# ScalarE takes a head's first exponentials ahead of the query copies and splits its table leaves; in the experts the table parts move one expert later and the wide select comes in two pieces

## The chip, the cores and the metric

The kernel runs on 8 cores of one Trainium2 chip, one launch. The time is that of the slowest core, in microseconds on the device. Five engines of a core matter here: TensorE (PE; its weight loads are listed apart as PEld), VectorE (DVE), ScalarE (ACT), GpSimd (POOL) and SyncE (SP), which issues most transfers. Each engine takes its instructions in the order of its program; semaphores join them.

## The reference

Two transformer layers on an input of 4 x 512 x 256, in float32. Layer 0: multi-head latent attention (16 heads of 128), then a mixture of 7 routed experts, two taken per token, and one shared expert. Layer 1: a second latent attention (16 heads), then a gated feed-forward whose weights are looked up in a table of 16 values. The parts that the change lies beside:

```python
# experts (layer 0); the shared expert has the same form
u  = jnp.einsum('nh,ehi->eni', xt, Wup) + bup[:, None, :]
g  = jax.nn.silu(jnp.einsum('eni,eij->enj', u, Wgate) + bgate[:, None, :]) * u
eo = jnp.einsum('enj,ejh->enh', g, Wdown) + bdown[:, None, :]
out = jnp.einsum('ne,enh->nh', probs, eo)
# feed-forward of layer 1: lut has 16 values, the index matrices are 688 x 256
w = lut[idx]
y = jnp.einsum('bsh,oh->bso', x, w)
```

## The kernel before

In the experts each core works on 512 positions. A core takes layer 0 (heads to about 157 us of the profile, experts 157 to 252), closes it (`between`, to 284), runs the heads of layer 1 (284 to 357) and the feed-forward (`finish`, 357 to 379). Matmuls in float32 are made of three products: each operand is split into a high part (ACT copies it, rounded) and a low part (POOL or DVE subtracts the high part from the whole).

**The table.** The weights of `finish` are made beside the other stages, in 15 chunks of 288 columns; chunks 6 to 8 lie beside the experts, 9 to 14 beside the heads of layer 1. A chunk takes:

- `lut_prepare` (DVE, L305): the index's bits, five short instructions.
- eight leaves, the table's 16 values taken in pairs by the lowest bit: `lut_leaves` (POOL, L324), and in layer 1 four of them by `lut_leaves_scalar` (ACT, L333).
- `lut_select` (DVE, L347), a tree of predicated copies over the eight leaves: the wide first level (`FIRST_LEVEL`, 128x1152), in layer 0's heads already taken in halves (`FIRST_LEFT`, `FIRST_RIGHT`, 128x576), then `LATER_LEVELS` (128x576 and 128x288).
- `lut_high` (ACT, L352, with the transfer of an index for two chunks later), `lut_low` (POOL, L360).

There is one buffer of leaves. So the leaves of a chunk wait for the `lut_low` of the one before (`lut.lo`), the selects for all eight leaves, `lut_high` for the end of the tree: a chain from chunk to chunk over three engines.

**The experts** (`experts`, L1197) run over e = 0 to 8, and each engine's program is a loop written by hand. `chunk_of` there is {0: 6, 2: 7, 4: 8}, so two experts share a chunk. In order, in the pass of e:

- DVE: `up_low(e)` writes UL (L1423), `glu(e-1)` writes G (L1447), `scale(e)` writes UP (L1438), `glu_low(e-1)` writes GL (L1452), then the later levels (e-2), `lut_prepare` (e), the wide select (e-1).
- ACT: `up_high(e)` writes UH (L1372), `high("up", e+2)` (L1366), `silu(e-1)` (L1379, tile all_gate), `high("gate", e+1)`, `glu_high(e-1)` (GH, L1385), `high("down", e)`, then `lut_high` (e-2).
- POOL: the low weights `low("up", e+2)`, `low("gate", e+1)`, `low("down", e)` (all L1276), each behind its high half of ACT, then `lut_low` (e-2) and the leaves (e).
- PE: `up(e)`, `gating(e-1)`, `down(e-2)`.

**The heads of layer 1** (`heads`, L728) run over 16 heads in 8 pairs p; chunks 9 to 14 belong to pairs 1 to 6. ACT takes for head h the exponentials of its first rows (`exps(h, 0)`, 128x256), for an even head the copies of the next pair's queries ahead of them (`queries`, QE and QO, L974 and L975), then the copies of turned probabilities of head h-2 (L989), `exps(h, 1)` (128x512), and after an odd head's the four leaves. DVE takes the inverse of a head's sums (L1077) when both exponentials are through, and the maxima (L1070) that the next exponentials wait for; the wide select of pair p-1 stands in the even head of pair p.

## Time and profile before

| | us |
|---|---|
| three runs | 382.75, 385.99, 386.34; median 385.99 |
| profiled execution: its own time | 381.42 |
| profiled execution: span of the slowest core (core 6) | 379.4 |
| spans of the eight cores | 376.3 to 379.4 |

| engine | busy us | share of the span |
|---|---|---|
| PE | 323.1 | 85% |
| DVE | 277.7 | 73% |
| ACT | 222.2 | 59% |
| POOL | 171.9 | 45% |

The span is that of the instructions of one core; the execution's own time holds 2.0 us more around it. The shares are means over stages with different limits, so that PE's 85% says little on a stage in which PE waits for another engine. The rows of the trace further down are from core 6.

### The profile page before, as it was taken

The numbers are of one execution on the slowest core, as the hardware profiler recorded it, in microseconds if no ns is written. First come the engines' busy times: TensorE is split into PE (matmuls) and PEld (weight loads), VectorE is DVE, ScalarE is ACT, GpSimd is POOL, SyncE is SP. The second block draws the span as 40 slices with busy tenths as digits, with TensorE's granted clock in tenths as the row PEclk, the third lists the DMA queues.
The fourth block names the chain that finished last, engine by engine and source line by source line (L and its number), as shares of the span: only waits on it lengthen the run. The fifth ranks groups of instructions, "written<-read, shape, count | busy, mean of one in ns | idle before, by whom it ended". The sixth has DMA issues, their size and how long they took to land. (4 is left out here: it accounts for less than half of the span.)

```text
span 379.4 us, 5851 instructions; the slowest of 8 cores (376.3 to 379.4 us)
## 1 busy us (share of the span) xinstructions
PE 323.1 (85%) x1772; PEld 230.9 (61%) x1772; DVE 277.7 (73%) x605; ACT 222.2 (59%) x569; POOL 171.9 (45%) x190
## 2 busy tenths in 40 slices
PE   5788989988979778699999698697988988887696
PEld 3565656645546444487677576475765656654596
DVE  2788988889787965105888979767876788887441
ACT  3745586575756565506547281655665888887530
POOL 1047335868777752334969695200200244444200
PEclk9989999999999898899999899999989999999999
DMA  7721130330501101061482646224300011110000
GB/s 173 207 71 31 39 108 14 91 110 5 194 18 44 40 6 44 9 219 29 141 250 97 188 106 130 86 71 145 119 3 0 16 30 31 32 31 15 15 0 29
DMA packets 16982, 28.32 MB, mean 75 GB/s; under 512 B 3156, under 2 KB 9520, under 8 KB 16824
## 3 DMA queue, kind: packets, MB, share of 16 engines
q1 hardware_dynamic: 15080, 26.04, 23.7%
q10 hardware_dynamic: 1872, 1.92, 1.8%
q8 instruction: 14, 0.23, 0.2%
q14 instruction: 16, 0.13, 0.1%
HBM read 27.63 MB, written 0.32 MB: 74 GB/s over the span
## 5 line engine op out<-in xcount | busy, mean ns | idle before, releaser
L324 POOL TENSOR_SCALAR all_lut_leaf<-all_lut_bit,all_lut_steps,all_lut_table 128x288 f32<-128x288 int32 x96 | 60.4, 648 | 30.5 <-issue 21.8
L347 DVE COPY_PREDICATED all_lut_leaf<-all_lut_bits,all_lut_leaf 128x576 f32<-128x576 uint8 (+2 forms) x50 | 52.1, 1052 | 9.9 <-POOL all_lut_leaf L324 5.4
L980 ACT ACTIVATE hd_probs<-hd_s_ps,hd_negmax 128x128 f32<-128x128 f32 (+1 forms) x64 | 33.1, 525 | 29.7 <-DVE hd_negmax L1070 29.3
L989 ACT ACTIVATE hd_probsT<-hd_t_ps 128x128 f32<-128x128 f32 (+1 forms) x64 | 24.8, 426 | 16.1 <-PE hd_t_ps L914 16.1
L360 POOL TENSOR_TENSOR all_lut_weights_lo<-all_lut_leaf,all_lut_weights_hi 128x288 fp32r<-128x288 f32 x15 | 12.3, 822 | 47.8 <-ACT all_lut_weights_hi L352 47.8
L1070 DVE TENSOR_REDUCE hd_negmax<-hd_s_ps 128x1 f32<-128x128 f32 (+1 forms) x64 | 27.2, 478 | 4.6 <-PE hd_s_ps L892 4.4
L914 PE MATMUL hd_t_ps<-all_identity,hd_probs 128*128 128x128 f32 x160 | 24.3, 283 | 5.9 <-ACT hd_probsT L989 5.9
L890 PE MATMUL hd_s_ps<-at0i_KO,hd_QO 128*128 128x128 f32 (+3 forms) x64 | 23.1, 471 | 4.2 <-ACT hd_probs L980 4.2
L914 PEld LDWEIGHTS hd_t_ps<-all_identity,hd_probs 128*128 128x128 f32 x160 | 18.0, 145 | 14.1 <-ACT hd_probs L980 8.2
L1423 DVE SCALAR_TENSOR_TENSOR moe_UL<-moe_up_ps,moe_b_up,moe_UH 128x512 fp32r<-128x512 f32 x16 | 11.2, 740 | 19.9 <-ACT moe_UH L1372 19.9
L1164 POOL TENSOR_TENSOR head_outputs<-head_outputs_unsplit,head_outputs 128x512 fp32r<-128x512 f32 (+1 forms) x14 | 17.2, 1228 | 18.4 <-ACT head_outputs L995 18.0
L890 PE MATMUL hd_s_ps<-at0i_KE,hd_QE 128*128 128x128 f32 (+3 forms) x64 | 23.5, 478 | 2.2 <-DVE folded L420 1.6
L922 PE MATMUL hd_o_ps<-hd_probsT,at0i_V 128*64 128x512 f32 (+3 forms) x128 | 20.6, 468 | 1.4 <-ACT hd_probsT L989 1.4
L1385 ACT ACTIVATE moe_GH<-moe_G 128x512 fp32r<-128x512 f32 x16 | 9.7, 632 | 19.2 <-DVE moe_G L1447 19.1
L82 PE MATMUL moe_down_ps<-moe_GH,moe_hi_down 128*128 128x512 f32 x32 | 13.8, 430 | 6.1 <-DVE moe_GL L1452 6.1
L1276 POOL TENSOR_TENSOR moe_lo_up<-at_moe_raw_up,moe_hi_up 128x512 fp32r<-128x512 f32 x8 | 11.3, 1410 | 15.9 <-ACT moe_hi_up L1366 15.9
L922 PEld LDWEIGHTS hd_o_ps<-hd_probsT,at0i_V 128*64 128x64 f32 x128 | 9.0, 144 | 13.6 <-issue 10.7
L352 ACT ACTIVATE all_lut_weights_hi<-all_lut_leaf 128x288 fp32r<-128x288 f32 x15 | 6.7, 444 | 18.0 <-DVE all_lut_leaf L347 18.0
L1447 DVE TENSOR_TENSOR moe_G<-moe_UP,all_gate 128x512 f32<-128x512 f32 x16 | 17.0, 1104 | 0.1
L914 PE MATMUL moe_up_ps<-all_identity,hd_probs 128*128 128x128 f32 x96 | 16.0, 277 | 1.1 <-DVE hd_probs L1086 1.1
L1160 POOL TENSOR_TENSOR hd_QE<-all_gate,hd_RS 64x512 f32<-64x512 f32 x7 | 10.7, 1525 | 11.3 <-DVE hd_RS L1052 10.2
L989 ACT ACTIVATE probsT<-moe_up_ps 128x256 f32<-128x256 f32 (+1 forms) x32 | 14.5, 480 | 2.0 <-PE moe_up_ps L914 1.4
(333 smaller groups left out, 1013.8 us busy)
## 6 DMA issues: line engine op xcount, KB each, us to landing
weights_to_fold<-in_fold SPq DMA_DIRECT2D x8, 640.0 KB, 5.1
at0i_stage_fold<-in_fold SPq DMA_DIRECT2D x8, 448.0 KB, 4.7
at_moe_raw_up<-in_w_up SPq DMA_DIRECT2D x8, 256.0 KB, 4.4
at_moe_raw_gate<-in_w_gate SPq DMA_DIRECT2D x8, 256.0 KB, 4.7
at_moe_raw_down<-in_w_down SPq DMA_DIRECT2D x8, 256.0 KB, 5.2
all_lut_index<-in_index ACTq DMA_DIRECT2D x13, 144.0 KB, 3.2
head_outputs_unsplit<-inv_sums SPq DMA_DIRECT2D x14, 128.0 KB, 3.0
at0i_stage_plain<-in_plain SPq DMA_DIRECT2D x8, 192.0 KB, 4.2
```

The costliest lines, as they stand in the source:

```text
L82: nc.tensor.matmul(out, w_hi, x_hi, start=first, stop=False)
L324: nc.gpsimd.tensor_scalar(g["leaf"][:, i, :], g["bit0"][:], g["steps"][:, i:i + 1], g["table"][:, 2 * i:2 * i + 1], ALU.mult, ALU.add).the ...
L347: nc.vector.copy_predicated(at[:, part, 0, :], mask, at[:, part, gap, :]).then_inc(lut.level_done, width // 2 if level == 1 else 1)
L360: nc.gpsimd.tensor_tensor(g["LL"][:, cols], g["leaf"][:, 0, :], plain(g["LH"][:, cols]), ALU.subtract).then_inc(lut.lo, 1)
L890: nc.tensor.matmul(out, q[:, p % 2, i * P:(i + 1) * P], kk[:, p % st.kbuf, 0:SEES[i] * P], start=True, stop=False)
L914: mm = nc.tensor.transpose(t_ps[i % 2][:, j * P:(j + 1) * P], PR[:, h % BACK, starts[i] + j, :], ident[:])
L922: mm = nc.tensor.matmul(o_ps[e * LAT:(e + 1) * LAT, FIRST[j] * P:NQ], st.V[:, j, :], PT[:, e, j, FIRST[j] * P:NQ], start=j == 0, stop=j == ...
L980: nc.scalar.activation(PR[:, h % BACK, starts[i]:starts[i + 1], :], score(h, i).rearrange("p (j n) -> p j n", j=SEES[i]), ACT.Exp, bias=NM ...
L989: nc.scalar.activation(PT[:, h % 2, 0:SEES[i], i * P:(i + 1) * P], t_ps[i % 2][:, 0:SEES[i] * P].rearrange("p (j n) -> p j n", j=SEES[i]), ...
L1070: nc.vector.tensor_reduce(NM[:, h % BACK, i:i + 1], score(h, i), AX.X, ALU.max, negate=True).then_inc(s.max_done, 1)
L1164: nc.gpsimd.tensor_tensor(st.outs.lo[:, p, :], scaled(p), plain(st.outs.hi[:, p, :]), ALU.subtract).then_inc(s.o_lo, 1)
L1447: V.tensor_tensor(G[:, m, :], UP[:, m, :], SG[:, m, :], ALU.mult).then_inc(s.glu_done, 1)
```

## The change

In the heads of layer 1 ACT takes `exps(h, 0)` ahead of the query copies, and the last two of its four leaves move from the end of the odd head to the next even head, behind the query copies. In the experts POOL's leaves move from the end of a pass to behind the `low("up")` of the next, `lut_low` from the end of a pass to behind the `low("up")` of the next; ACT's `lut_high` moves from the end of a pass to the next one, between `up_high` and `high("up")`; on DVE the left half of the wide select stays where the whole one was, and the right half goes with the later levels, one pass on.

```diff
@@ heads, scalar
             for i in range(TILES - 2):
                 exps(h, i)
+            if layer == 1:
+                exps(h, 0)
             if e == 0 and p + 1 < PAIRS:
                 queries(p + 1)
-            exps(h, TILES - 2)
+            if layer == 0:
+                exps(h, TILES - 2)
+            if layer == 1 and e == 0 and p - 1 in chunk_of:
+                lut_leaves_scalar(nc, act, g, lut, chunk_of[p - 1], range(LUT_HALF - 2, LUT_HALF))
             if e == 0 and p >= 3:
                 out_high(p - 3)
...
             if e == 1 and p in chunk_of and POOL_LEAVES < LUT_HALF:
-                lut_leaves_scalar(nc, act, g, lut, chunk_of[p], range(POOL_LEAVES, LUT_HALF))
+                lut_leaves_scalar(nc, act, g, lut, chunk_of[p], range(POOL_LEAVES, LUT_HALF - 2 * layer))
@@ experts, gpsimd
             for e in range(EXPERTS):
                 if e + 2 < EXPERTS:
                     low("up", e + 2)
+                if e - 3 in chunk_of:
+                    lut_low(nc, pool, g, lut, chunk_of[e - 3])
+                if e - 1 in chunk_of:
+                    lut_leaves(nc, pool, g, lut, chunk_of[e - 1])
                 if e >= 1 and e + 1 < EXPERTS:
                     low("gate", e + 1)
                 low("down", e)
-                if e - 2 in chunk_of:
-                    lut_low(nc, pool, g, lut, chunk_of[e - 2])
-                if e in chunk_of:
-                    lut_leaves(nc, pool, g, lut, chunk_of[e])
@@ experts, scalar
                 if e < EXPERTS:
                     up_high(e)
+                if e - 3 in chunk_of:
+                    lut_high(nc, act, a, g, lut, chunk_of[e - 3])
                 if e + 2 < EXPERTS:
                     high("up", e + 2)
...
                 if e < EXPERTS:
                     high("down", e)
-                if e - 2 in chunk_of:
-                    lut_high(nc, act, a, g, lut, chunk_of[e - 2])
@@ experts, vector
                 if e - 2 in chunk_of:
-                    lut_select(nc, dve, g, lut, chunk_of[e - 2], LATER_LEVELS)
+                    lut_select(nc, dve, g, lut, chunk_of[e - 2], (FIRST_RIGHT,) + LATER_LEVELS)
                 if e in chunk_of:
                     lut_prepare(nc, dve, g, lut, chunk_of[e])
                 if e - 1 in chunk_of:
-                    lut_select(nc, dve, g, lut, chunk_of[e - 1], FIRST_LEVEL)
+                    lut_select(nc, dve, g, lut, chunk_of[e - 1], (FIRST_LEFT,))
```

The orders below are those of the programs, with lines of before (the lines of after are 5 higher in the experts). On POOL in the experts, from the last low weights ahead of chunk 6's leaves to the first behind chunk 7's (moe_lo_* are the low weights), before:

```order
L1276 TENSOR_TENSOR moe_lo_down<-at_moe_raw_down,moe_hi_down 128x512
L324 TENSOR_SCALAR all_lut_leaf<-all_lut_bit,all_lut_steps,all_lut_table 128x288 x8
L1276 TENSOR_TENSOR moe_lo_up<-at_moe_raw_up,moe_hi_up 128x512
L1276 TENSOR_TENSOR moe_lo_gate<-at_moe_raw_gate,moe_hi_gate 128x512
L1276 TENSOR_TENSOR moe_lo_down<-at_moe_raw_down,moe_hi_down 128x512
L1276 TENSOR_TENSOR moe_lo_up<-at_moe_raw_up,moe_hi_up 128x512
L1276 TENSOR_TENSOR moe_lo_gate<-at_moe_raw_gate,moe_hi_gate 128x512
L1276 TENSOR_TENSOR moe_lo_down<-at_moe_raw_down,moe_hi_down 128x512
L360 TENSOR_TENSOR all_lut_weights_lo<-all_lut_leaf,all_lut_weights_hi 128x288
L324 TENSOR_SCALAR all_lut_leaf<-all_lut_bit,all_lut_steps,all_lut_table 128x288 x8
L1276 TENSOR_TENSOR moe_lo_up<-at_moe_raw_up,moe_hi_up 128x512
```

and the same stretch of POOL with the change:

```order
L1281 TENSOR_TENSOR moe_lo_down<-at_moe_raw_down,moe_hi_down 128x512
L1281 TENSOR_TENSOR moe_lo_up<-at_moe_raw_up,moe_hi_up 128x512
L324 TENSOR_SCALAR all_lut_leaf<-all_lut_bit,all_lut_steps,all_lut_table 128x288 x8
L1281 TENSOR_TENSOR moe_lo_gate<-at_moe_raw_gate,moe_hi_gate 128x512
L1281 TENSOR_TENSOR moe_lo_down<-at_moe_raw_down,moe_hi_down 128x512
L1281 TENSOR_TENSOR moe_lo_up<-at_moe_raw_up,moe_hi_up 128x512
L1281 TENSOR_TENSOR moe_lo_gate<-at_moe_raw_gate,moe_hi_gate 128x512
L1281 TENSOR_TENSOR moe_lo_down<-at_moe_raw_down,moe_hi_down 128x512
L1281 TENSOR_TENSOR moe_lo_up<-at_moe_raw_up,moe_hi_up 128x512
L360 TENSOR_TENSOR all_lut_weights_lo<-all_lut_leaf,all_lut_weights_hi 128x288
L324 TENSOR_SCALAR all_lut_leaf<-all_lut_bit,all_lut_steps,all_lut_table 128x288 x8
```

One `low("up")` has come ahead of each `lut_low` and each run of leaves. On ACT in the experts, around chunk 6's `lut_high` (L352), before:

```order
L1385 ACTIVATE moe_GH<-moe_G 128x512 x2
L1366 ACTIVATE moe_hi_down<-at_moe_raw_down 128x512
L352 ACTIVATE all_lut_weights_hi<-all_lut_leaf 128x288
L302 DMA all_lut_index<-in_index 128x288
L1372 ACTIVATE moe_UH<-moe_up_ps,moe_b_up 128x512 x2
L1366 ACTIVATE moe_hi_up<-at_moe_raw_up 128x512
L1379 ACTIVATE all_gate<-moe_gate_ps,moe_b_gate 128x512 x2
```

and with the change:

```order
L1390 ACTIVATE moe_GH<-moe_G 128x512 x2
L1371 ACTIVATE moe_hi_down<-at_moe_raw_down 128x512
L1377 ACTIVATE moe_UH<-moe_up_ps,moe_b_up 128x512 x2
L352 ACTIVATE all_lut_weights_hi<-all_lut_leaf 128x288
L302 DMA all_lut_index<-in_index 128x288
L1371 ACTIVATE moe_hi_up<-at_moe_raw_up 128x512
L1384 ACTIVATE all_gate<-moe_gate_ps,moe_b_gate 128x512 x2
```

The two UH have passed `lut_high`; the high half of the up weights still stands behind it. On ACT in the heads of layer 1, from an odd head's second exponentials to the next even head's (hd_probs from moe_down_ps are the 128x512, from moe_gate_ps the 128x256 ones), before:

```order
L980 ACTIVATE hd_probs,hd_sums<-moe_down_ps,hd_negmax 128x512
L333 ACTIVATE all_lut_leaf<-all_lut_bit,all_lut_table,all_lut_steps 128x288 x4
L974 ACTIVATE hd_QE<-moe_up_ps 64x256
L975 ACTIVATE hd_QO<-moe_up_ps 64x256
L980 ACTIVATE hd_probs,hd_sums<-moe_gate_ps,hd_negmax 128x256
L995 ACTIVATE head_outputs_54<-head_outputs_unsplit 128x256
L989 ACTIVATE probsT_57<-moe_up_ps 128x2x128
L989 ACTIVATE probsT_57<-moe_up_ps 128x4x128
L980 ACTIVATE hd_probs,hd_sums<-moe_down_ps,hd_negmax 128x512
```

and with the change:

```order
L980 ACTIVATE hd_probs,hd_sums<-moe_down_ps,hd_negmax 128x512
L333 ACTIVATE all_lut_leaf<-all_lut_bit,all_lut_table,all_lut_steps 128x288 x2
L980 ACTIVATE hd_probs,hd_sums<-moe_gate_ps,hd_negmax 128x256
L974 ACTIVATE hd_QE<-moe_up_ps 64x256
L975 ACTIVATE hd_QO<-moe_up_ps 64x256
L333 ACTIVATE all_lut_leaf<-all_lut_bit,all_lut_table,all_lut_steps 128x288 x2
L995 ACTIVATE head_outputs_54<-head_outputs_unsplit 128x256
L989 ACTIVATE probsT_57<-moe_up_ps 128x2x128
L989 ACTIVATE probsT_57<-moe_up_ps 128x4x128
L980 ACTIVATE hd_probs,hd_sums<-moe_down_ps,hd_negmax 128x512
```

The first exponentials of the even head have passed two leaves and the query copies; the instructions between the two second exponentials are the same ones.

## Rows read from the trace of the kernel before

**Rows 1.** Windows, core 6: us, then PE, PEld, DVE, ACT, POOL busy (xinstructions), PEclk, DMA, GB/s

```profile
200.00:220.00 20.00, 16.80 (x66) 13.03 (x65) 17.82 (x25) 10.54 (x20) 16.72 (x16) 0.91 0.53 138
```

**Rows 2.** Timeline, DVE in the experts: start, us, operation, count, [idle before <-releaser]

```profile
195.70 1.32 DVE L347 COPY_PREDICATED all_lut_leaf<-all_lut_bits,all_lut_leaf 128x576 f32<-128x576 uint8 x2
...
198.80 1.41 DVE L1423 SCALAR_TENSOR_TENSOR moe_UL<-moe_up_ps,moe_b_up,moe_UH 128x512 fp32r<-128x512 f32 x2 [1.05 <-ACT moe_UH L1372]
200.13 1.35 DVE L1447 TENSOR_TENSOR moe_G<-moe_UP,all_gate 128x512 f32<-128x512 f32 x2
...
205.17 2.50 DVE L347 COPY_PREDICATED all_lut_leaf<-all_lut_bits,all_lut_leaf 128x1152 f32<-128x1152 uint8 x1 [1.03 <-issue]
...
208.87 3.44 DVE L1447 TENSOR_TENSOR moe_G<-moe_UP,all_gate 128x512 f32<-128x512 f32 x2
...
213.67 2.31 DVE L1452 TENSOR_TENSOR moe_GL<-moe_G,moe_GH 128x512 fp32r<-128x512 f32 x2
215.90 1.31 DVE L347 COPY_PREDICATED all_lut_leaf<-all_lut_bits,all_lut_leaf 128x576 f32<-128x576 uint8 x2
```

**Rows 3.** Timeline, POOL in the experts

```profile
197.58 0.84 POOL L360 TENSOR_TENSOR all_lut_weights_lo<-all_lut_leaf,all_lut_weights_hi 128x288 fp32r<-128x288 f32 x1 [2.95 <-ACT all_lut_weights_hi L352]
198.63 6.45 POOL L324 TENSOR_SCALAR all_lut_leaf<-all_lut_bit,all_lut_steps,all_lut_table 128x288 f32<-128x288 int32 x8 [0.20 <-POOL all_lut_weights_lo L360]
205.04 1.30 POOL L1276 TENSOR_TENSOR moe_lo_up<-at_moe_raw_up,moe_hi_up 128x512 fp32r<-128x512 f32 x1
206.30 2.49 POOL L1276 TENSOR_TENSOR moe_lo_gate<-at_moe_raw_gate,moe_hi_gate 128x512 fp32r<-128x512 f32 x1
...
218.81 1.72 POOL L324 TENSOR_SCALAR all_lut_leaf<-all_lut_bit,all_lut_steps,all_lut_table 128x288 f32<-128x288 int32 x3 [0.20 <-POOL all_lut_weights_lo L360]
```

**Rows 4.** Timeline, ACT in the experts

```profile
197.06 0.45 ACT L352 ACTIVATE all_lut_weights_hi<-all_lut_leaf 128x288 fp32r<-128x288 f32 x1 [3.80 <-DVE all_lut_leaf L347]
197.50 1.27 ACT L1372 ACTIVATE moe_UH<-moe_up_ps,moe_b_up 128x512 fp32r<-128x512 f32 x2
198.66 0.63 ACT L1366 ACTIVATE moe_hi_up<-at_moe_raw_up 128x512 fp32r<-128x512 f32 x1
```

**Rows 5.** Lines by form, the selects of DVE: ns min/median/max, forms

```profile
L347 DVE COPY_PREDICATED all_lut_leaf<-all_lut_bits,all_lut_leaf x50: 481/800/2497, 42.9 to 349.7; 128x576 f32<-128x576 uint8 x25, 128x288 f32<-128x288 uint8 x15, 128x1152 f32<-128x1152 uint8 x10
```

**Rows 6.** Timeline, DVE at the last expert

```profile
239.17 1.41 DVE L1423 SCALAR_TENSOR_TENSOR moe_UL<-moe_up_ps,moe_b_up,moe_UH 128x512 fp32r<-128x512 f32 x2 [1.78 <-ACT moe_UH L1372]
```

**Rows 7.** Timeline, ACT in a pair of layer 1's heads

```profile
324.70 0.69 ACT L980 ACTIVATE hd_probs<-moe_down_ps,hd_negmax 128x512 f32<-128x512 f32 x1 [0.88 <-DVE hd_negmax L1070]
325.38 2.17 ACT L333 ACTIVATE all_lut_leaf<-all_lut_bit,all_lut_table,all_lut_steps 128x288 f32<-128x288 int32 x4
327.45 0.36 ACT L974 ACTIVATE hd_QE<-moe_up_ps 64x256 f32<-64x256 f32 x1
...
328.23 0.47 ACT L980 ACTIVATE hd_probs<-moe_gate_ps,hd_negmax 128x256 f32<-128x256 f32 x1
...
333.67 0.69 ACT L980 ACTIVATE hd_probs<-moe_down_ps,hd_negmax 128x512 f32<-128x512 f32 x1 [0.88 <-DVE hd_negmax L1070]
```

**Rows 8.** Timeline, DVE in the same pair

```profile
328.46 1.43 DVE L347 COPY_PREDICATED all_lut_leaf<-all_lut_bits,all_lut_leaf 128x1152 f32<-128x1152 uint8 x1
...
330.57 0.17 DVE L1077 RECIPROCAL hd_inv_sums<-hd_sums 128x2 f32<-128x2 f32 x1 [0.37 <-ACT hd_probs L980]
```

**Rows 9.** Timeline, PE in the same pair

```profile
328.85 0.70 PE L890 MATMUL moe_gate_ps<-at_KO,hd_QO 128*128 128x256 f32 x2 [1.21 <-ACT hd_probs L980]
```

**Rows 10.** Timeline, PE in the experts behind its waits

```profile
215.52 0.47 PE L82 MATMUL moe_down_ps<-moe_GH,moe_hi_down 128*128 128x512 f32 x1 [3.20 <-DVE moe_GL L1452]
...
217.37 0.63 PE L84 MATMUL moe_down_ps<-moe_GH,moe_lo_down 128*128 128x512 f32 x1
...
236.22 0.39 PE L84 MATMUL moe_down_ps<-moe_GH,moe_lo_down 128*128 128x512 f32 x1
...
240.68 0.47 PE L82 MATMUL moe_gate_ps<-moe_UH,moe_hi_gate 128*128 128x512 f32 x1 [1.98 <-ACT all_gate L1379]
```

## The prediction

> **What bounds the kernel now.** I read the page's busy shares first and set them aside, since PE's share is a mean over all stages. Then I read windows of busy time over the experts, the timelines of DVE, POOL and ACT there, and the same timelines for one pair of layer 1's heads, because the diff touches these two stages alone.
>
> In the experts no engine is full: of 20 us DVE is busy for 17.82, PE for 16.80, POOL for 16.72, ACT for 10.54 [rows 1]. What repeats is two experts and one chunk of the table. One chunk's tree ends at 195.70 + 1.32 = 197.02 and the next one's at 215.90 + 1.31 = 217.21 [rows 2]: a period of 20.2 us. Between them runs a chain. `lut_high` starts at 197.06 [rows 4], `lut_low` at 197.58, the leaves run from 198.63 to 205.08 [rows 3], 8.06 us after the tree's end. The wide select starts at 205.17 after 1.03 us in which DVE had nothing, and takes 2.50 [rows 2]; alone it takes 1.43 [rows 8], so 1.07 of it is waiting. POOL's low up, which ran from 205.04 to 206.34 [rows 3], covers just that time. Conversely the next low of POOL, 1.30 by itself, took 2.49 beside the select [rows 3]. G likewise took 3.44 among POOL's lows, against 1.35 without them [rows 2]. I read this as DVE operations with two operands in SBUF and POOL's subtractions taking turns, whole instructions at a time. After the select DVE is busy to the tree's end (UL, G, UP, GL, later levels). DVE waits in two places per period: 1.03 for the leaves, and 1.05 for UH, which stands behind `lut_high` on ACT [rows 2, 4]. At the last expert that wait is 1.78 [rows 6].
>
> In layer 1's heads a pair lasts 333.67 - 324.70 = 8.97 us [rows 7]. Its loop runs: ACT's second exponentials of the odd head, four leaves, QE and QO, first exponentials of the even head, output copies, second exponentials; then DVE's reciprocal after 0.37 idle [rows 8], the later levels and maxima, and again ACT, which waited 0.88 for a maximum [rows 7]. ACT has no wait inside its part. PE waits 1.21 for the first exponentials [rows 9], but PE isn't in this loop.
>
> **Heads of layer 1.** The change permutes instructions inside ACT's stretch, so the loop's sum is unchanged. Two leaves are later: leaves 4 to 7 were through at 325.38 + 2.17 = 327.55. Now two leaves (1.09), the exponentials (0.47), QE and QO (328.23 - 327.45 = 0.78), then two leaves (1.09) follow 325.38, which gives 328.81 [rows 7]. The wide select can start near 328.84 instead of 328.46 [rows 8], 0.38 later. DVE's 0.37 of idle time ahead of the reciprocal takes that up. PE's 1.21 goes, and buys nothing. What a pair costs lies between nothing and 0.38, in six pairs with chunks 0 to 2.3 us; I take 0.2 in all, near the lower end, since the cover is as long as the delay.
>
> **Experts: the waits that go.** UH now passes `lut_high`. UL then no longer waits 1.05, but inside a period this time isn't won, because the next select waits for the leaves anyway. At the last UL no leaves follow: 1.8 us is won there [rows 6].
>
> **Experts: the chain.** With T the tree's end, the new order is `lut_high` (0.45), high half of the up weights (0.63) [rows 4], low up from T + 1.15 for 1.25 to 1.30 [rows 3], and only then `lut_low`, at T + 2.40. UL runs earlier, so G is ready about T + 2.1 (prepare to T + 0.75, UL 1.33); it waits for the low up, and one instruction of it (about 0.65, half of 1.35) goes ahead of `lut_low`. `lut_low` (0.84) then ends at 3.85 or so. After the 0.20 of hand-over [rows 3] the leaves start at about 3.95 to 4.1. Eight leaves alone take 8 x 1.72/3 = 4.6 [rows 3]. In the old period the two pairs of G and GL made 6.45 of them, 1.85 more; here one G and the GL pair fall on them, 0.35 + 0.95 = 1.3. They end at T + 9.85, 1.8 later than the 8.06 of before.
>
> **Experts: the pieces.** A half of the wide select takes 0.80: that is the median of all selects, of which half (25 of 50) have this shape [rows 5]. The left half meets POOL's next low, now the gate's, at once: 1.25 + 0.80 = 2.05 instead of 2.50, a gain of 0.45. The right half adds 0.84 with its hand-over to the chain's end. UL, G, UP and GL between them stay as they are. A whole period grows by 1.8 - 0.45 + 0.84 = 2.2, to 22.4 us.
>
> **The sum.** Chunk 6 has no `lut_low` ahead: its leaves come behind one low up more than before, which costs between nothing and 1.30 [rows 3]; I take 1.1, near the upper end, since POOL has no other wait there that would hide it. 1.1 - 0.45 + 0.84 = 1.5. Chunk 7: 2.2. Chunk 8: 2.2, less 1.1, since the up weights are used up by then and one G meets no low (half of the 3.44 - 1.35 that the lows cost): 1.1. The last UL gives 1.8 back. Together 1.5 + 2.2 + 1.1 - 1.8 = 3.0 us; with 0.2 from the heads 3.2. Against the execution's own 381.42 that is 384.6. The median of the runs is 385.99, 1.2% above this execution; on it the sum gives **389.2 us**.
>
> **What stays covered.** PE is busy 16.80 of 20 us [rows 1], and a longer period gives it more slack. The low up that stood behind the leaves ended at 206.34 [rows 3], 9.3 us after the tree; now it ends 2.4 us after it, so PE gets these weights earlier. The index transfer moves with `lut_high` and has a period of over 20 us to land. The two low weights that now stand behind the leaves instead of ahead (gate, down) are used by PE one pass later; without that cover their 2 x 1.25 would be late by as much as the leaves, 1.8.
>
> **Rivals.**
> *PE at the lower clock (slower).* Behind its 3.20 us wait PE's matmuls took 0.63 where the others take 0.39; behind a wait of 1.98 they didn't [rows 10]. These are the chip's two levels, 1.2 and 2.4 GHz; the granted mean of that window was 0.91 [rows 1]. If the longer period makes PE wait so long at the experts' end too, 12 matmuls lose 0.24 each there, 2.9 us, or 2.3 by the spacing of their starts: 391.5. For it: DVE's wait for the leaves becomes about 2.8 us. Against it: inside a period this loss is hidden by PE's slack. The Trainium skill ("TensorE: Matmul & The Clock Gate", the HAM clock gate) says that the gate goes by how busy PE has lately been; the trace agrees in so far as only the longest wait brought 0.63.
> *The right half meets a low too (slower).* Should the right half, three times, have to wait for one of POOL's lows as the wide select did, that is up to 3 x 1.25 = 3.75 more: 392.9. Against it: POOL has emptied its list by then, and its next low waits for ACT. The Trainium skill ("SBUF — State Buffer", SBUF: two separate sides) calls the ports that DVE and POOL share an exclusive lock for the whole instruction; the trace's 2.50 for a select of 1.43 agrees. By it two pieces can lose the lock twice.
> *Nothing is moved on balance.* If G and the leaves interleave better than I count and the right half falls into time in which DVE would have waited, the sum is near 0: 386.
> *The leaves are in time (faster).* If DVE nowhere waits for the leaves, the waits for UH (1.05 + 1.05 + 1.78) and for leaves (3 x 1.03) go, and the pieces cost 0.8: -6.2, 379.8. It decides if the low up ahead of `lut_low` takes no time from the chain; ACT's order speaks against it, since that low up's high half stands behind `lut_high`.
> *The heads gain PE's wait (faster).* Were PE in the loop, 6 x 1.21 = 7.3 would go, with 3.0 lost in the experts: 381.7. Against it: the maxima that ACT waits for are DVE's, and DVE reaches them only after the reciprocal.
>
> **How the numbers follow.** Chances: the forecast 0.43 (its own range 387 to 391.5, which holds the bounds of the heads and of chunk 6), lower clock 0.16, second meeting 0.08, nothing 0.15, leaves in time 0.10, heads 0.08. About 1% (3.9 us) is what a measurement of this kernel can tell from no change; the forecast's 0.8% stands just inside, so 0.29 of its 0.43 counts as the same and 0.14 as slower. Same: 0.29 + 0.15 + 0.02 of the lower clock, where it costs less = 0.46. Slower: 0.14 + 0.14 + 0.08 = 0.36. Faster: 0.10 + 0.08 = 0.18. The range reaches from 381.5, at the heads' case, to 392.5, at the second meeting, and leaves out the leaves in time and half of the second meeting, 0.14.
>
> **What would show it.** In the changed trace: a period of about 22.4 us between the ends of two trees; leaves ending near T + 9.85; the idle time ahead of UL gone; the idle time ahead of the left half near 2.8; the left half about 2.0 long; a pair of heads still about 9.0. It is wrong if the leaves end before T + 8.5, if the left half starts without a wait, or if the pair shrinks by more than 0.3.

## The result and the profile after

The changed kernel is slower: the ratio of its runs to those of before is **1.0093, 95% interval 1.0059 to 1.0128**, about 3.6 us on 386. The medians over 21 runs each lie closer, 386.12 and 385.82 us; the ratio leaves out runs in which half of the chip was disturbed. The forecast was +3.2 us, 0.8%.

The page of the profile after, its head and its line of granted clock in 40 slices:

```profile
span 383.9 us, 5857 instructions; the slowest of 8 cores (379.1 to 383.9 us)
...
PEclk9989999999999899899999899999999999999699
```

The dip to 6 three slices from the end is new: before, the ten last slices stood at 9. I cut the span at four instructions, the first UL, the last GL, the first 512-wide exponentials of layer 1's heads and the last ones. Two cores of the kernel after stand beside the slowest of before:

| stretch, us | before, core 6 | after, core 0 | after, core 3 |
|---|---|---|---|
| start to first UL | 174.74 | 173.02 | 172.89 |
| experts, to last GL | 73.55 | 78.57 | 75.40 |
| to the heads' first 512-wide exponentials | 40.36 | 38.48 | 39.55 |
| heads of layer 1 | 62.76 | 63.35 | 63.27 |
| behind the heads | 27.97 | 30.52 | 30.57 |
| span | 379.4 | 383.9 | 381.7 |

On all eight cores: experts 73.5 to 73.6 before and 75.4 to 78.6 after; heads 62.7 to 62.8 and 63.3 to 63.4; behind the heads 28.0 on all before, 30.5 to 30.6 on five cores after. The start differs by core in both kernels (170.4 to 174.7) and holds no edit.

**The chain on a core whose selects got through.** DVE's timeline on core 3 after, one period of the experts, answers to [rows 2]:

```profile
194.18 2.17 DVE L347 COPY_PREDICATED all_lut_leaf<-all_lut_bits,all_lut_leaf 128x576 f32<-128x576 uint8 x3
...
196.99 1.40 DVE L1428 SCALAR_TENSOR_TENSOR moe_UL<-moe_up_ps,moe_b_up,moe_UH 128x512 fp32r<-128x512 f32 x2
198.31 2.29 DVE L1452 TENSOR_TENSOR moe_G<-moe_UP,all_gate 128x512 f32<-128x512 f32 x2
...
206.07 1.89 DVE L347 COPY_PREDICATED all_lut_leaf<-all_lut_bits,all_lut_leaf 128x576 f32<-128x576 uint8 x1 [2.66 <-POOL all_lut_leaf L324]
...
209.18 3.40 DVE L1452 TENSOR_TENSOR moe_G<-moe_UP,all_gate 128x512 f32<-128x512 f32 x2
...
213.94 2.31 DVE L1457 TENSOR_TENSOR moe_GL<-moe_G,moe_GH 128x512 fp32r<-128x512 f32 x2
216.17 2.17 DVE L347 COPY_PREDICATED all_lut_leaf<-all_lut_bits,all_lut_leaf 128x576 f32<-128x576 uint8 x3
```

The idle time ahead of UL is gone and stands ahead of the left half, 2.66 us. The right half and the later levels take 2.17 where the later levels alone took 1.31. From tree end (196.35) to tree end (218.34) it is 22.0 us, 1.8 more than before. POOL on the same core, against [rows 3]:

```profile
197.53 1.30 POOL L1281 TENSOR_TENSOR moe_lo_up<-at_moe_raw_up,moe_hi_up 128x512 fp32r<-128x512 f32 x1 [4.43 <-ACT moe_hi_up L1371]
198.79 1.26 POOL L360 TENSOR_TENSOR all_lut_weights_lo<-all_lut_leaf,all_lut_weights_hi 128x288 fp32r<-128x288 f32 x1
200.56 5.48 POOL L324 TENSOR_SCALAR all_lut_leaf<-all_lut_bit,all_lut_steps,all_lut_table 128x288 f32<-128x288 int32 x8 [0.51 <-POOL all_lut_weights_lo L360]
206.01 1.29 POOL L1281 TENSOR_TENSOR moe_lo_gate<-at_moe_raw_gate,moe_hi_gate 128x512 fp32r<-128x512 f32 x1
207.25 1.82 POOL L1281 TENSOR_TENSOR moe_lo_down<-at_moe_raw_down,moe_hi_down 128x512 fp32r<-128x512 f32 x1
```

and ACT there, against [rows 4]:

```profile
196.38 0.44 ACT L352 ACTIVATE all_lut_weights_hi<-all_lut_leaf 128x288 fp32r<-128x288 f32 x1 [3.49 <-DVE all_lut_leaf L347]
```

With T the tree's end, the chain is as forecast: low up at T + 1.2, `lut_low` at T + 2.4, the leaves' end 9.7 us after the tree's.

**The shut-out** (a select that waits for more than one of POOL's lows). DVE and POOL at the same place on core 0, where the left half takes 5.60 us:

```profile
206.27 5.60 DVE L347 COPY_PREDICATED all_lut_leaf<-all_lut_bits,all_lut_leaf 128x576 f32<-128x576 uint8 x1 [2.68 <-POOL all_lut_leaf L324]
...
213.09 1.28 DVE L1452 TENSOR_TENSOR moe_G<-moe_UP,all_gate 128x512 f32<-128x512 f32 x2
```

```profile
206.21 1.28 POOL L1281 TENSOR_TENSOR moe_lo_gate<-at_moe_raw_gate,moe_hi_gate 128x512 fp32r<-128x512 f32 x1
207.46 1.28 POOL L1281 TENSOR_TENSOR moe_lo_down<-at_moe_raw_down,moe_hi_down 128x512 fp32r<-128x512 f32 x1
208.71 1.28 POOL L1281 TENSOR_TENSOR moe_lo_up<-at_moe_raw_up,moe_hi_up 128x512 fp32r<-128x512 f32 x1
209.96 1.25 POOL L1281 TENSOR_TENSOR moe_lo_gate<-at_moe_raw_gate,moe_hi_gate 128x512 fp32r<-128x512 f32 x1
```

Engines did not take turns here: POOL ran all four lows it had, each at its full speed, and the select came through when POOL had nothing more. On core 3 it came through after one low, and the next low took 1.82 for it. G then finds no lows and takes 1.28 instead of 3.40, so the net loss is 5.60 - 1.89 - 2.12 = 1.6 us: chunk to chunk 23.6 instead of 22.0. In chunk 8 POOL had three lows ready; there the select came through after two of them (3.12, core 1) or after all three (4.34 and 4.35, cores 2 and 0). Of 16 left halves of chunks 7 and 8 on the eight cores, 7 were shut out so; of 8 of chunk 6, ahead of which DVE had waited only 0.97 us, none.

**The first chunk.** Its `lut_prepare` now meets the low up that passed the leaves; its three last instructions took 1.55 us where they take 0.40 elsewhere (core 0):

```profile
176.44 1.55 DVE L315 TENSOR_SCALAR all_lut_bits<-all_lut_bits 128x72 int32<-128x72 int32 x3
```

The leaves start right behind that low up, 4.64 us after the first UL (177.66 - 173.02). Before, they started 3.68 us after it (178.42 - 174.74). POOL on core 0 after, then on core 6 before:

```profile
176.31 1.36 POOL L1281 TENSOR_TENSOR moe_lo_up<-at_moe_raw_up,moe_hi_up 128x512 fp32r<-128x512 f32 x1 [0.19 <-DVE all_lut_bits L310]
177.66 6.48 POOL L324 TENSOR_SCALAR all_lut_leaf<-all_lut_bit,all_lut_steps,all_lut_table 128x288 f32<-128x288 int32 x8
...
178.42 6.47 POOL L324 TENSOR_SCALAR all_lut_leaf<-all_lut_bit,all_lut_steps,all_lut_table 128x288 f32<-128x288 int32 x8 [0.55 <-issue]
```

**The heads.** ACT's stretch of one pair on core 0, against [rows 7]:

```profile
326.40 0.69 ACT L980 ACTIVATE hd_probs<-moe_down_ps,hd_negmax 128x512 f32<-128x512 f32 x1 [0.88 <-DVE hd_negmax L1075]
...
327.08 1.14 ACT L333 ACTIVATE all_lut_leaf<-all_lut_bit,all_lut_table,all_lut_steps 128x288 f32<-128x288 int32 x2
328.12 0.46 ACT L980 ACTIVATE hd_probs<-moe_gate_ps,hd_negmax 128x256 f32<-128x256 f32 x1
...
331.59 0.70 ACT L980 ACTIVATE hd_probs<-moe_down_ps,hd_negmax 128x512 f32<-128x512 f32 x1
```

The same instructions now take 331.59 - 326.40 = 5.19 us instead of 329.74 - 324.70 = 5.04, of which 0.13 shows in the period of a pair (9.10 to 9.12 against 8.97). Four periods make the 0.52 us.

**The clock.** Windows behind the heads (us, PE, PEld, DVE, ACT, POOL busy, PEclk, DMA, GB/s), core 0, where the heads' last exponentials start at 353.4:

```profile
356.00:358.00 2.00, 1.54 (x12) 1.03 (x14) 0.00 (x0) 0.71 (x2) 0.73 (x1) 0.74 0.00 0
358.00:360.00 2.00, 0.83 (x8) 0.44 (x6) 0.43 (x1) 0.40 (x2) 0.00 (x0) 0.50 0.00 0
360.00:362.00 2.00, 1.98 (x9) 2.00 (x10) 1.28 (x4) 1.26 (x1) 0.00 (x0) 0.50 0.00 0
362.00:364.00 2.00, 2.00 (x12) 2.00 (x11) 0.42 (x1) 0.39 (x1) 0.00 (x0) 0.55 0.03 8
```

and core 1, where they start at 352.2:

```profile
356.00:358.00 2.00, 0.81 (x13) 0.53 (x9) 0.47 (x2) 0.46 (x2) 0.30 (x1) 1.00 0.00 0
358.00:360.00 2.00, 2.00 (x17) 2.00 (x18) 1.25 (x4) 1.55 (x2) 0.00 (x0) 1.00 0.03 8
```

At a granted 0.50, that is at 1.2 GHz, core 0 gets 9 matmuls through in 2 us where core 1 gets 17, and needs 30.5 us from the heads' last exponentials on, core 1 at full clock 28.1. The stretch between experts and heads varies too. The whole of it on core 6 of before, then on cores 0 and 4 of the kernel after, and a part of it on core 4:

```profile
248.30:288.60 40.30, 34.84 (x204) 27.18 (x202) 29.41 (x70) 22.41 (x52) 2.63 (x2) 0.92 0.25 79
...
251.60:290.10 38.50, 32.11 (x204) 24.22 (x202) 29.62 (x69) 22.22 (x53) 2.62 (x2) 1.00 0.27 83
...
246.00:290.00 44.00, 37.72 (x204) 28.96 (x202) 30.09 (x70) 22.30 (x53) 2.62 (x2) 0.84 0.24 73
...
274.00:286.00 12.00, 11.94 (x50) 9.81 (x51) 6.50 (x18) 5.96 (x17) 0.00 (x0) 0.50 0.00 1
```

The same 204 matmuls take 38.5 us at a mean granted clock of 1.00, 40.4 at 0.92 and 44.0 at 0.84. On core 4 PE is full in the part shown and runs at 1.2 GHz throughout. The stretch takes 39.9 to 40.5 on all cores of before, so those too ran a part of it at 1.2 GHz, and core 0 of the kernel after won 1.9 us there.

### The profile page after: what moved, and what is told of

Same layout as the page of the kernel before. It is cut to its first block and busy times, and to the rows that moved or that the text cites. A ratio compares the mean times of both kernels' runs of the same rounds, so it can differ in the third digit from the quotient of the medians.

```text
span 383.6 us, 5857 instructions; the slowest of 8 cores (379.1 to 383.9 us)
## 1 busy us (share of the span) xinstructions
PE 323.8 (84%) x1772; PEld 231.5 (60%) x1772; DVE 283.6 (74%) x608; ACT 222.2 (58%) x569; POOL 168.3 (44%) x190
## 5 line engine op out<-in xcount | busy, mean ns | idle before, releaser
L324 POOL TENSOR_SCALAR all_lut_leaf<-all_lut_bit,all_lut_steps,all_lut_table 128x288 f32<-128x288 int32 x96 | 58.5, 624 | 29.9 <-issue 20.8
L347 DVE COPY_PREDICATED all_lut_leaf<-all_lut_bits,all_lut_leaf 128x576 f32<-128x576 uint8 (+2 forms) x53 | 59.0, 1123 | 14.9 <-POOL all_lut_leaf L324 11.5
L360 POOL TENSOR_TENSOR all_lut_weights_lo<-all_lut_leaf,all_lut_weights_hi 128x288 fp32r<-128x288 f32 x15 | 13.2, 880 | 41.1 <-ACT all_lut_weights_hi L352 41.1
L1169 POOL TENSOR_TENSOR head_outputs<-head_outputs_unsplit,head_outputs 128x512 fp32r<-128x512 f32 (+1 forms) x14 | 19.4, 1385 | 16.7 <-ACT head_outputs L995 16.4
L82 PE MATMUL moe_gate_ps<-moe_UH,moe_hi_gate 128*128 128x512 f32 x32 | 14.7, 458 | 8.7 <-issue 7.3
L1281 POOL TENSOR_TENSOR moe_lo_up<-at_moe_raw_up,moe_hi_up 128x512 fp32r<-128x512 f32 x8 | 10.5, 1306 | 23.4 <-ACT moe_hi_up L1371 23.2
L922 PE MATMUL hd_o_ps<-hd_probsT,at0i_V 128*64 128x512 f32 (+3 forms) x128 | 19.0, 439 | 1.4 <-ACT hd_probsT L989 1.4
L1281 POOL TENSOR_TENSOR moe_lo_down<-at_moe_raw_down,moe_hi_down 128x512 fp32r<-128x512 f32 x8 | 10.8, 1354 | 13.1 <-ACT moe_hi_down L1371 13.1
L352 ACT ACTIVATE all_lut_weights_hi<-all_lut_leaf 128x288 fp32r<-128x288 f32 x15 | 6.7, 444 | 17.0 <-DVE all_lut_leaf L347 17.0
L980 ACT ACTIVATE hd_probs<-moe_down_ps,hd_negmax 128x512 f32<-128x512 f32 x16 | 11.0, 687 | 7.8 <-DVE hd_negmax L1075 7.6
```

The lines of the kernel that those rows point to most:

```text
L82: nc.tensor.matmul(out, w_hi, x_hi, start=first, stop=False)
L324: nc.gpsimd.tensor_scalar(g["leaf"][:, i, :], g["bit0"][:], g["steps"][:, i:i + 1], g["table"][:, 2 * i:2 * i + 1], ALU.mult, ALU.add).the ...
L347: nc.vector.copy_predicated(at[:, part, 0, :], mask, at[:, part, gap, :]).then_inc(lut.level_done, width // 2 if level == 1 else 1)
L360: nc.gpsimd.tensor_tensor(g["LL"][:, cols], g["leaf"][:, 0, :], plain(g["LH"][:, cols]), ALU.subtract).then_inc(lut.lo, 1)
L922: mm = nc.tensor.matmul(o_ps[e * LAT:(e + 1) * LAT, FIRST[j] * P:NQ], st.V[:, j, :], PT[:, e, j, FIRST[j] * P:NQ], start=j == 0, stop=j == ...
L980: nc.scalar.activation(PR[:, h % BACK, starts[i]:starts[i + 1], :], score(h, i).rearrange("p (j n) -> p j n", j=SEES[i]), ACT.Exp, bias=NM ...
```

## The experiments

All ratios are to the kernel before, run on the same chip beside them, with 95% intervals. "Experts" is the length from the first UL to the last GL on the eight cores.

**heads_only**: the edits of the heads alone, in the kernel before.

```diff
+            if layer == 1:
+                exps(h, 0)
             if e == 0 and p + 1 < PAIRS:
                 queries(p + 1)
-            exps(h, TILES - 2)
+            if layer == 0:
+                exps(h, TILES - 2)
+            if layer == 1 and e == 0 and p - 1 in chunk_of:
+                lut_leaves_scalar(nc, act, g, lut, chunk_of[p - 1], range(LUT_HALF - 2, LUT_HALF))
...
-                lut_leaves_scalar(nc, act, g, lut, chunk_of[p], range(POOL_LEAVES, LUT_HALF))
+                lut_leaves_scalar(nc, act, g, lut, chunk_of[p], range(POOL_LEAVES, LUT_HALF - 2 * layer))
```

> The part in layer 1's heads alone; experts as before. In the changed kernel a pair took 9.10 us against 8.97. Theory: four pairs x 0.13 = 0.5 us more, the experts' period back at 20.19 us, their length (first UL to last GL) at 73.6, and a ratio near 1.001. Open is the stretch behind the heads, which took 30.5 us on five cores of the changed kernel and 28.0 on the three others and on all of before: if the heads' new order brings the lower clock there, some cores show 30.5 here too and the ratio comes to 1.003 to 1.008; if not, all show 28.0.

Measured: 1.0038 (1.0002 to 1.0073); heads 63.3 to 63.4 us, 0.5 more; experts 73.5 to 73.7; one core of eight shows 30.5 behind the heads, and it was the slowest core of that execution. The 0.5 us is the heads' own, whatever the experts do. The interval leaves open whether the ratio holds more than that.

**experts_only**: the other edits alone, heads as before.

> The part in the experts alone; heads as before. Theory: first UL to last GL takes 75.4 us on cores where the left half takes 1.9, and up to 78.6 where it is shut out for 3 to 5.6; pairs of heads 8.97; ratio 1.005 to 1.008, since the slowest of eight cores is nearly always one of the shut-out ones. If the stretch behind the heads is slow because of the heads' part, it takes 28.0 on all cores here; if it comes of anything that shifts PE's times, some cores take 30.5 here too.

Measured: 1.0147 (1.0107 to 1.0188); experts 75.3 to 77.2; heads 62.8 to 62.9; one core with 30.6 behind the heads; 43.8 and 43.9 between experts and heads on two cores. 5 of 16 left halves were shut out. The slowdown comes with the experts' part. Its size missed the 1.005 to 1.008 expected, and is not below that of the whole change (1.0093); the longer experts alone don't make it. In the trace the slowest core (core 5, 384.0 us) has experts of 75.4, with no shut-out, and lost 3.5 us between experts and heads instead. A core shows the lower clock behind the heads without the heads' edits, so these are not its condition.

**left_gated**: the changed kernel, and POOL waits behind the leaves for the left half.

```diff
                 if e - 1 in chunk_of:
                     lut_leaves(nc, pool, g, lut, chunk_of[e - 1])
+                    pool.wait_ge(lut.level_done, LUT_LEVELS * chunk_of[e - 1] + 1)
```

> The changed kernel with one wait more: after each run of leaves in the experts POOL waits for the left half before it goes on with its lows. Theory (the left half itself takes 0.8 and the rest is POOL's lows): it takes 0.8 on all cores in all three chunks; chunk to chunk about 21.0 and 19.9 us instead of 22.0 to 23.6 and 20.8 to 22.3; first UL to last GL 72 to 73.5; ratio 0.995 to 1.003. Rival (the length of 1.9 to 5.6 is not POOL's doing, or comes back at G): the left half stays long on some cores, or G takes what it gains and the periods stay at 22.0; ratio 1.005 to 1.01.

Measured: 1.0037 (1.0016 to 1.0059). Experts 72.2 to 72.3 on every core. DVE on core 0:

```profile
205.31 0.82 DVE L347 COPY_PREDICATED all_lut_leaf<-all_lut_bits,all_lut_leaf 128x576 f32<-128x576 uint8 x1 [2.67 <-POOL all_lut_leaf L324]
...
207.32 2.44 DVE L1453 TENSOR_TENSOR moe_G<-moe_UP,all_gate 128x512 f32<-128x512 f32 x2
...
211.12 3.27 DVE L1458 TENSOR_TENSOR moe_GL<-moe_G,moe_GH 128x512 fp32r<-128x512 f32 x2
```

The half takes 0.80 to 0.82 on all 24 places, chunk to chunk 20.9 and 19.8: so its 1.9 to 5.6 was POOL's lows. G's gain (2.44 instead of 3.40) goes to GL (3.27 instead of 2.31). The experts are now 1.3 us shorter than before, and still the kernel isn't faster: the heads cost 0.5, four cores take 43.6 to 44.0 between experts and heads, and three 30.5 to 30.8 behind the heads.

**experts_gated**: left_gated with the heads as before.

> left_gated without the part in layer 1's heads. Theory: first UL to last GL 72.2 us as there, 1.4 less than before; pairs of heads 8.97; ratio 0.996, less the 0.5 us of the heads that left_gated paid (1.0037). Rival: left_gated lost its gain to the lower clock between the experts and the heads (43.6 us there on half of the cores against 40.4 before), and so would this: ratio 1.002 or above.

Measured: 1.0024 (0.9999 to 1.0049), the rival. Experts 72.2 to 72.3, heads 62.7 to 62.9, behind the heads 28.0 to 28.1 on all cores; but five cores take 43.6 to 43.9 between experts and heads, 3.4 us more than before. What the experts won was lost there at the lower clock.

**uh_first**: the kernel before with UH ahead of `lut_high`, the rest as it was.

```diff
                 if e < EXPERTS:
                     up_high(e)
+                if e - 3 in chunk_of:
+                    lut_high(nc, act, a, g, lut, chunk_of[e - 3])
                 if e + 2 < EXPERTS:
                     high("up", e + 2)
...
-                if e - 2 in chunk_of:
-                    lut_high(nc, act, a, g, lut, chunk_of[e - 2])
```

> The kernel before with one edit: UH passes lut_high on ACT, as in the change; POOL's order, the whole wide select and the heads stay. Theory (UH's wait costs only where no leaves follow): UL's idle time of 1.05 goes and turns into a longer wait for the leaves, periods stay at 20.2, the last UL gains 1.8; first UL to last GL 71.8 instead of 73.6; ratio 0.995. Rival: the low up is later by lut_high and the weights' wait reaches PE, or the earlier G meets the leaves worse: no gain, ratio 1.000 or above.

Measured: 1.0035 (0.9994 to 1.0077), where 0.995 was expected. The last UL's gain is there (1.8 us on every core), and three cores have experts of 71.8. On the other five one select was shut out; DVE on core 3, and the two outer ones of the five lows beside it:

```profile
204.29 7.44 DVE L347 COPY_PREDICATED all_lut_leaf<-all_lut_bits,all_lut_leaf 128x1152 f32<-128x1152 uint8 x1 [2.15 <-issue]
```

```profile
204.18 1.30 POOL L1276 TENSOR_TENSOR moe_lo_up<-at_moe_raw_up,moe_hi_up 128x512 fp32r<-128x512 f32 x1
...
209.16 1.28 POOL L1276 TENSOR_TENSOR moe_lo_gate<-at_moe_raw_gate,moe_hi_gate 128x512 fp32r<-128x512 f32 x1
```

Neither the halves nor POOL's new order is needed for it. POOL's order and the select are those of before, where 24 of 24 selects came through after one low ([rows 2]: 2.50). What differs is that DVE, rid of its wait for UH, had been idle for 2.15 us instead of 1.03.

**uh_first_filler** and **filler_timed**: uh_first with DVE kept busy by two reductions into an unused tile.

```diff
                 if e - 1 in chunk_of:
+                    for m in range(DC):
+                        V.tensor_reduce(FILL[:, e - 1 + m:e + m], X[:, m, :], AX.X, ALU.max)
                     lut_select(nc, dve, g, lut, chunk_of[e - 1], FIRST_LEVEL)
```

> uh_first with two reductions of DVE more (128x512, results unused, about 1.2 us together) between GL and each wide select. In uh_first DVE had waited 2.15 us ahead of the selects of chunks 7 and 8, and on 5 of 16 the select was shut out by POOL's lows (6.24 or 7.45 us); where it had waited 1.03 (chunk 6, and all three chunks of the kernel before) on none. Theory (it hangs on how long DVE has been idle when its select meets a POOL low): the idle time falls to about 1.0, and no select takes more than 2.6. Rival (it hangs on POOL having its lows ready, or on chance): still about 5 of 16.

> The kernel of uh_first_filler, with its idle reductions of DVE, timed. Theory (the shut-outs were what took uh_first's gain of 1.8 us): ratio 0.993 to 0.998, below uh_first's 1.0035, though DVE does more. Rival (the lower clock between experts and heads and behind the heads took it): 1.000 or above.

Measured: no select above 2.6 us in two traces, 48 selects; 32 of them are those of chunks 7 and 8, of which uh_first had 5 of 16 shut out. DVE on core 3 of uh_first_filler:

```profile
198.42 1.27 DVE L1471 TENSOR_REDUCE moe_fill<-all_x 128x1 f32<-128x512 f32 x2
200.66 2.50 DVE L347 COPY_PREDICATED all_lut_leaf<-all_lut_bits,all_lut_leaf 128x1152 f32<-128x1152 uint8 x1 [0.97 <-issue]
```

Useless work on DVE removes the shut-out; experts 71.7 to 71.8 on all cores. Over all traces without a gate, 17 of 48 first-level selects of the experts were shut out that DVE reached after 2.1 us of idle time or more, and none of 144 that it reached after 1.03 or less. Whether shut out or not, the select starts the same time after the last leaf (0.09 us for the whole, 0.03 for the half, behind an idle DVE). The time did not follow: filler_timed 1.0064 (1.0030 to 1.0099), the rival. Five of its cores take 30.5 to 30.7 behind the heads, two 43.8 between experts and heads, and its heads take 63.1, 0.3 more, which I can't explain.

**uh_first_gated** and **uh_gated_again** (one kernel): uh_first, and POOL waits behind the leaves for the whole wide select.

```diff
                 if e in chunk_of:
                     lut_leaves(nc, pool, g, lut, chunk_of[e])
+                    pool.wait_ge(lut.level_done, LUT_LEVELS * chunk_of[e] + 2)
```

> The kernel before with UH ahead of lut_high, and with POOL waiting behind each run of leaves in the experts until the wide select is through. Theory (POOL's lows cost the select 1.07 each time, and up to 5 us when it is shut out): the select takes 1.43 on all cores, chunk to chunk 18.6 to 19.3 us instead of 20.2, the last UL gains 1.8, first UL to last GL 68 to 69.5 instead of 73.6; ratio 0.984 to 0.990. Rival: POOL's five lows behind the select come so late that G and GL lose what the select gained, or PE waits for weights: 71.8 and a ratio of 0.995 or above.

> The kernel of uh_first_gated once more, the fastest one, timed beside the kernel before anew. Theory: first UL to last GL 70.7 us on all cores, ratio again 0.986 to 0.994. Rival (the first ratio of 0.9899 was luck with the clock between experts and heads): 0.996 or above.

Measured: 0.9899 (0.9857 to 0.9940) and 0.9894 (0.9853 to 0.9935). It beats both kernels. DVE on core 0 of uh_gated_again:

```profile
206.17 1.47 DVE L347 COPY_PREDICATED all_lut_leaf<-all_lut_bits,all_lut_leaf 128x1152 f32<-128x1152 uint8 x1 [2.15 <-issue]
...
208.83 2.42 DVE L1448 TENSOR_TENSOR moe_G<-moe_UP,all_gate 128x512 f32<-128x512 f32 x2
...
212.61 3.31 DVE L1453 TENSOR_TENSOR moe_GL<-moe_G,moe_GH 128x512 fp32r<-128x512 f32 x2
215.84 2.43 DVE L347 COPY_PREDICATED all_lut_leaf<-all_lut_bits,all_lut_leaf 128x576 f32<-128x576 uint8 x2
```

The select takes 1.47 instead of 2.50 and G 2.42 instead of 3.44, but GL and the later levels meet the lows instead, 1.0 and 1.1 more. So chunk to chunk stays at 20.2 for chunk 7, where I expected 18.6 to 19.3, and falls to 19.0 for chunk 8, which has a low less. Experts 70.7 to 70.8 (68 to 69.5 expected), 2.8 us less than before, 1.8 of it from the last UL; in uh_gated_again 39.5 to 40.3 us follow on all cores, and 28.0 to 28.2 behind the heads, so here the gain came through.

**hi_up_first** and **hi_up_whole**: experts_gated with the high half of the up weights ahead of `lut_high` (diff), and that with the wide select in one piece.

```diff
+                if e + 2 < EXPERTS:
+                    high("up", e + 2)
                 if e - 3 in chunk_of:
                     lut_high(nc, act, a, g, lut, chunk_of[e - 3])
-                if e + 2 < EXPERTS:
-                    high("up", e + 2)
```

> experts_gated with one edit on ACT: the high half of the up weights (high of up, e+2) goes ahead of lut_high instead of behind it, so that the low up which stands ahead of lut_low on POOL no longer waits for the tree. Theory (the forecast's main term: low up ahead of lut_low lengthens the chain from tree to leaves): the leaves end about 8.1 us after lut_high's start instead of 9.7, chunk to chunk 19.3 to 20.4 us instead of 20.9, of which up to 1.1 may be given back where the earlier low meets GL; first UL to last GL 69 to 71.5; ratio 0.985 to 0.998. Rival (the chain isn't the bound): 20.9 stays.

> hi_up_first with the wide select in one piece, at the left half's place, and POOL waiting for all of it. Theory (each piece has a price of its own, 0.81 twice against 1.43): chunk to chunk 0.2 us less than hi_up_first. Rival (the right half lies in time that is free at its place): the whole one delays POOL's lows by 0.63 more and they meet DVE later, chunk to chunk the same or up to 0.6 more.

Measured: 0.9991 (0.9934 to 1.0048) and 0.9945 (0.9906 to 0.9984); experts 71.7 to 71.8 and 71.3 to 71.4. POOL and DVE on core 0 of hi_up_first:

```profile
190.36 1.76 POOL L1276 TENSOR_TENSOR moe_lo_up<-at_moe_raw_up,moe_hi_up 128x512 fp32r<-128x512 f32 x1
194.74 0.84 POOL L360 TENSOR_TENSOR all_lut_weights_lo<-all_lut_leaf,all_lut_weights_hi 128x288 fp32r<-128x288 f32 x1 [2.62 <-ACT all_lut_weights_hi L352]
196.08 6.63 POOL L324 TENSOR_SCALAR all_lut_leaf<-all_lut_bit,all_lut_steps,all_lut_table 128x288 f32<-128x288 int32 x8 [0.51 <-POOL all_lut_weights_lo L360]
```

```profile
190.87 3.31 DVE L347 COPY_PREDICATED all_lut_leaf<-all_lut_bits,all_lut_leaf 128x576 f32<-128x576 uint8 x3
...
211.74 3.25 DVE L347 COPY_PREDICATED all_lut_leaf<-all_lut_bits,all_lut_leaf 128x576 f32<-128x576 uint8 x3
```

The leaves end 8.5 us after `lut_high`'s start (194.21) instead of 9.7. But the earlier low up meets the tree: three selects take 3.3 instead of 2.17, and chunk 7 still takes 20.8. Chunk 8, where no low up is left by then, falls from 19.8 to 18.3: there the chain's gain of 1.5 stands. The ratio of hi_up_first missed the 0.985 to 0.998 expected; three of its cores take 43.8 us between experts and heads again. The whole select saves 0.15 per chunk against two halves, about the 0.2 expected.

**before_again**: the kernel before once more, for its trace.

> The kernel before once more, for its trace: do the two stretches with differing clocks differ here too? If they hang on chance alone, some cores show 30.5 us behind the heads and something other than 40.0 to 40.5 between experts and heads; if they hang on the program's times, all eight show 28.0 and 40.0 to 40.5 as in the first trace.

Measured: experts 73.5 to 73.7, 40.0 to 40.5 between experts and heads, 28.0 to 28.2 behind the heads on all eight cores, as in the first trace (39.9 to 40.5 and 28.0 to 28.1). So the two stretches that hang on the clock are steady where the program's times are, and scatter between cores in most kernels with moved times, those without any shut-out too; in uh_gated_again they don't.

## Why the prediction came out where it did

**The sum.** 3.2 us were forecast, about 3.6 measured, inside the range and in the likeliest case. That it is so near is in part luck: terms missed in both directions. What the forecast's own terms came to, on cores without a shut-out, is 1.85 in the experts and 0.52 in the heads, 2.4 us. The rest is shut-outs, 1.6 each in chunk 7, and the lower clock; the sum had both at nothing.

**The chain (+1.8).** Right in its way, and 1.6 in size: the leaves end 9.7 us after the tree, where it was 8.06 before and 9.85 in the forecast. `lut_low` starts at T + 2.4. G and GL delay `lut_low` by 0.42, the leaves' start by 0.31 and the leaves themselves by 0.9; the forecast had about 0.6 and 1.3. hi_up_first undid the link of low up and `lut_low` and shortened the way from `lut_high` to the leaves' end by 1.2.

**UH ahead of `lut_high`.** Right in both halves: nothing inside a period, 1.8 at the last UL (tree 8 to last GL 10.9 before, 9.1 after). What it also did was not seen: the idle time that moved ahead of the select is the condition of the shut-out.

**The left half (-0.45).** This is the step that failed, "the left half meets POOL's next low ... at once: 1.25 + 0.80 = 2.05". It holds where the two engines take turns (1.89), not on 7 of the 16 places in chunks 7 and 8, where it took 3.1 to 5.6. I had read the turns from selects of before, all of which DVE reached after 1.03 us of waiting, and moved them to a select that it reached after 2.66. The rival with a second meeting put the loss at the right half and priced it at one low more; the right half met none (three selects in 2.17), the left one met two of POOL's lows at least, and mostly all that were ready. The Trainium skill ("SBUF — State Buffer", SBUF: two separate sides) has whichever of the two instructions starts first keep the shared ports to its end; the trace agrees for each low (1.28 us at full speed). Which engine comes next while the select waits is seen both ways here: the select on core 3, POOL's next low on core 0.

**The right half (+0.84).** Right: 2.17 - 1.31 = 0.86.

**The periods.** On cores without a shut-out 22.0 for chunk 7 (forecast 22.4) and 20.8 for chunk 8, +0.6 (forecast +1.1). Chunk 6 came to +1.2 (forecast +1.5), in the forecast's way: the low up ahead made the leaves start 0.96 later (forecast 1.1), the left half gained 0.60 (0.45), the right half cost 0.86 (0.84). Its longer `lut_prepare` costs nothing, as DVE still waits 0.97 for the leaves. Experts +1.85 in all where 3.0 was forecast; with two shut-outs +5.0. Since the slowest of eight cores sets the time and four of them had a select shut out in this execution, the cheaper sum is seldom the one that counts.

**The heads (+0.2).** Mis-sized: 0.52. The cover held: DVE's reciprocal comes 0.82 us after the start of the second exponentials (332.41 on core 0), before 0.83. What grew, by 0.15, is ACT's stretch of the same instructions, which the forecast held fixed.

**The lower clock.** As a rival it was placed at the experts' end. The traces show it behind the heads (+2.5 on five cores) and between experts and heads (38.5 to 44.0 instead of 39.9 to 40.5). No edit lies in either, but for the first pair's query copies. PE also ran its matmuls at 0.63 in the period after waiting 4.28 us for the shut-out left half:

```profile
213.26 0.48 PE L82 MATMUL moe_gate_ps<-moe_UH,moe_hi_gate 128*128 128x512 f32 x1 [4.28 <-issue]
...
213.97 0.63 PE L84 MATMUL moe_gate_ps<-moe_UH,moe_lo_gate 128*128 128x512 f32 x1
```

That loss is in the period's 23.6 already. That a gain can be lost in the later stretches is shown by experts_gated, which is faster in the experts and as fast in the heads, and yet not faster. What in PE's times makes one core fall and another not stays open: ahead of the window from 274 PE had been busy for 1.50 of 4 us on core 4, and for 1.45 of 4 on core 3 of left_gated, which kept the full clock.

**The faster cases.** Neither came: the leaves were not in time (2.66 of waiting), and a pair of heads did not shrink though PE's wait went.

## What to carry to other kernels

A price read for two engines that share a resource holds for the way they met in that trace; when an edit takes a wait from one of them, look at how long that engine will be idle when they next meet, since here a select that came through after one POOL instruction 144 times of 144, with 1.03 us of idle time or less ahead of it, was shut out by two to five on 17 of 48 places once its engine had been idle for 1.1 us longer or more. If such a meeting can't be moved, order it by a semaphore: one wait on POOL turned 1.9 to 7.4 us into 0.8 (a half) or 1.5 (the whole), and together with one part of the change (UH ahead of `lut_high`) it gave a kernel 1% faster than before. Judge a gain by the stretches behind it too, stage by stage and on all cores: 1.3 us won in the experts were lost where PE ran at its lower clock.

## What the runs showed of the hardware that was not expected

- A DVE select with two operands in SBUF, meeting a run of POOL subtractions, came through after one of them (1.9 us for a half, 2.5 for the whole), after two of three (3.1) or only after all three to five (4.3 to 7.45), with the same start within 0.01 us. After at least 2.1 us of idle time on DVE 17 of 48 waited for more than one, 14 of them for all; after at most 1.03 none of 144. Why the idle time matters is not known; that it does is shown by the filler.
- A DVE instruction of one input, `lut_prepare`'s masks of 128x72, was held up by a POOL subtraction as well: 1.55 us for three instead of 0.40, to just behind the end of the low up.
- The changed kernel ran the stretch behind the heads in 28.0 or in 30.5 us on the cores of one execution, at a granted clock of 1.00 or of 0.50 to 0.74 for some 8 us of it, and the stretch ahead of the heads in 38.5 to 44.0 us at a mean granted clock of 1.00 to 0.84.
